# fc1's 192 channels split 128 and 64, with the tails on two partition halves, and the mixed layer's first transposes between fc1's two steps

## What was changed

fc1's input is laid out anew: 128 channels of all tokens on the 128 partitions, and the 64 tail channels with half of the tokens on partitions 0 to 63 and the other half on 64 to 127. An fc1 step takes four tiles instead of two: first a product of ones and the bias (rounded F32R value on one partition, its remainder on another) into each of two banks, then four tail matmuls of 64 partitions that alternate between the partition halves and the banks, then four matmuls of 128 partitions. The first two pairs of transposes move from slot 4 to slot 1, between the two steps, with their copies on ScalarE. A step waits for both evacuations of the step before it. The channel statistics become three passes of 128 partitions by 512 instead of four of 96 by 512; the product that averages channels to groups becomes four small ones; the bias is loaded four times and prepared on ScalarE and VectorE ahead of the first step.

```diff
...
-        gmean = sb("gmean", [CUT, CUT])
+        gmean = sb("gmean", [P, 2, 2, P])
         gmask = sb("gmask", [P, 2, GROUPS])
         ones = sb("ones", [P, P])
-        fc1_w = sb("fc1_w", [CUT + 1, 2, CE])
+        fc1_main = sb("fc1_main", [P, CE])
+        fc1_tail = sb("fc1_tail", [P, CE])
+        bias_raw = sb("bias_raw", [P, 2 * CE])
+        fc1_bias = sb("fc1_bias", [P, 2 * CE], F32R)
+        ones_r = sb("ones_r", [P, P], F32R)
...
-        xT = [sb(f"xT{r}", [CUT + 1, 2, S]) for r in range(COL_RING)]
+        xT = [sb(f"xT{r}", [P, S + HALF_S]) for r in range(COL_RING)]
         xs = [sb(f"xs{r}", [P, TILES, C]) for r in range(ROW_RING)]
-        bn1 = sb("bn1", [CUT, 2, 2, 6])
-        stat1 = sb("stat1", [CUT, 2, 2])
-        gstat1 = sb("gstat1", [CUT, 2, 2])
-        square1 = sb("square1", [CUT, 2])
-        var1 = sb("var1", [CUT, 2])
-        rstd1 = sb("rstd1", [CUT, 2])
-        shift1 = sb("shift1", [CUT, 2])
+        bn1 = sb("bn1", [P, 3, 6])
+        stat1 = sb("stat1", [P, 2, 2])
+        gstat1 = sb("gstat1", [P, 2, 2])
+        square1 = sb("square1", [P, 2])
+        var1 = sb("var1", [P, 2])
+        rstd1 = sb("rstd1", [P, 2])
+        shift1 = sb("shift1", [P, 2])
...
             load_cols(0)
             for dst, src in (
                 (gmean[:], group_mean),
-                (fc1_w[0:CUT, 0, :], fc1_cat[0:CUT]), (fc1_w[0:CUT, 1, :], fc1_cat[CUT:C]),
-                (fc1_w[CUT:CUT + 1, 1, 0:C], fc1_b),
-                (fc1_w[CUT:CUT + 1, 1, C:CE], router_b.rearrange("(a e) -> a e", a=1)),
+                (fc1_main[:], fc1_cat[0:P]), (fc1_tail[0:TAIL], fc1_cat[P:C]), (fc1_tail[TAIL:P], fc1_cat[P:C]),
                 (ident[:], identity), (gmask[:], group_mask),
             ):
                 sp.dma_start(dst, src).then_inc(first_in, 16)
+            sp.wait_ge(bias_cleared, 1)
+            for row in range(0, P, 32):
+                sp.dma_start(bias_raw[row:row + 1, :], fc1_bias2).then_inc(first_in, 16)
...
-            def fc1(i, p):
-                if p == 0:
+            def fc1(i, quad):
+
+                if quad == 0:
                     pe.wait_ge(xhat_ready, i + 1)
-
-                if PAIRS * i + p >= 2:
-                    pe.wait_ge(gelu_done, PAIRS * i + p - 1)
+                if i == 0 and quad == 0:
+                    pe.wait_ge(bias_ready, 1)
+
+                if PAIRS * i + 2 * quad >= 2:
+                    pe.wait_ge(gelu_done, PAIRS * i + 2 * quad)
                 cols = xT[i % COL_RING]
+                rows = [slice(TAIL * b, TAIL * b + TAIL) for b in range(2)]
+                for b in range(2):
+                    nc.tensor.matmul(f1_ps[b][:, 0:2 * CE], ones_r[rows[b], :], fc1_bias[rows[b], :],
+                                     start=True, stop=False)
                 for a in range(2):
-                    tile = slice(P * (2 * p + a), P * (2 * p + a) + P)
-                    nc.tensor.matmul(f1_out[p % 2][:, a, :], cols[0:CUT, 0, tile], fc1_w[0:CUT, 0, :],
-                                     start=True, stop=False)
-                    last = nc.tensor.matmul(f1_out[p % 2][:, a, :], cols[:, 1, tile], fc1_w[:, 1, :],
-                                            start=False, stop=True)
-                last.then_inc(fc1_done, 1)
+                    tile = slice(S + P * (2 * quad + a), S + P * (2 * quad + a) + P)
+                    for b in range(2):
+                        nc.tensor.matmul(f1_out[b][:, a, :], cols[rows[b], tile], fc1_tail[rows[b], :],
+                                         start=False, stop=False)
+                for b in range(2):
+                    for a in range(2):
+                        j = 4 * quad + 2 * b + a
+                        last = nc.tensor.matmul(f1_out[b][:, a, :], cols[:, P * j:P * j + P], fc1_main[:],
+                                                start=False, stop=a == 1)
+                    last.then_inc(fc1_done, 1)
 
             def group_norm1(i):
 
@@ -345,8 +364,11 @@
                     pe.wait_ge(x1_ready, PAIRS * (i - 3))
                 if i >= 1:
                     pe.wait_ge(gn1_read, i)
-                nc.tensor.matmul(gn1_out, gmean[:], stat1[:].rearrange("p g k -> p (g k)"),
-                                 start=True, stop=True).then_inc(gn1_done, 1)
+                for g in range(2):
+                    for part in range(2):
+                        last = nc.tensor.matmul(gn1_out[:, 2 * g:2 * g + 2], gmean[:, part, g, :], stat1[:, part, :],
+                                                start=part == 0, stop=part == 1)
+                last.then_inc(gn1_done, 1)
...
-                    if slot < 4 and 0 <= i < T:
-                        fc1(i, slot)
+                    if slot in (0, 2) and 0 <= i < T:
+                        fc1(i, slot // 2)
 
                     for image in {(-2, 5): [0], (0, 0): [1], (1, 0): [2]}.get((i, slot), [i + 2] if slot == 6 and 1 <= i < T - 2 else []):
                         group_norm1(image)
                     if 0 <= t < T:
-                        if slot == 4:
-                            if t == 0:
-                                pe.wait_ge(second_in, 16 * SECOND_LOADS)
+                        if slot == 1:
                             transposes(t, 0)
                             transposes(t, 1)
                         elif slot in (5, 6):
+                            if t == 0 and slot == 5:
+                                pe.wait_ge(second_in, 16 * SECOND_LOADS)
                             fc2(t, slot - 5)
                             transposes(t, slot - 3)
...
-                place = xT[i % COL_RING][0:CUT, g, :]
+                place = xT[i % COL_RING][:, S * g:S + HALF_S * g]
                 last = nc.scalar.activation(place, place, ACT.Identity, bias=shift1[:, g:g + 1],
...
+            nc.scalar.activation(ones_r[:], ones[:], ACT.Identity)
+            act.wait_ge(first_in, 16 * FIRST_LOADS)
+            nc.scalar.activation(fc1_bias[:], bias_raw[:], ACT.Identity).then_inc(bias_high, 1)
...
-                    if slot == 4 and 0 <= t < T:
+                    if slot == 1 and 0 <= t < T:
                         out_of_psum(t, 0)
+                        out_of_psum(t, 1)
                     if slot == 4 and 0 <= i < T:
                         act.wait_ge(shifted, i + 1)
                         nc.scalar.activation(tanh[:], shift[:], ACT.Tanh, scale=0.5).then_inc(tanh_ready, 1)
-                    if 4 <= slot <= 6 and 0 <= t < T:
+                    if 5 <= slot <= 6 and 0 <= t < T:
...
-                for h in range(2):
-                    half = slice(S // 2 * h, S // 2 * h + S // 2)
-                    last = nc.vector.bn_stats(bn1[:, g, h, :], cols[0:CUT, g, half])
+                for h in (0, 1) if g == 0 else (2,):
+                    last = nc.vector.bn_stats(bn1[:, h, :], cols[:, HALF_S * h:HALF_S * h + HALF_S])
...
+                    dve.wait_ge(bias_high, 1)
+                    for row in (32, 96):
+                        last = nc.vector.tensor_tensor(fc1_bias[row:row + 32, :], bias_raw[row:row + 32, :],
+                                                       fc1_bias[row:row + 32, :].bitcast(F32), ALU.subtract)
+                    last.then_inc(bias_ready, 1)
...
-            "x_cols": np.ascontiguousarray(turned.reshape(T, H * W, 2, CUT).transpose(0, 3, 2, 1)),
+            "x_cols": np.ascontiguousarray(np.concatenate([
+                turned[:, :, :, :P].transpose(0, 3, 1, 2).reshape(T, P, H * W),
+                turned[:, :, :, P:].reshape(T, TILES // 4, 2, 2, P, TAIL).transpose(0, 2, 5, 1, 3, 4)
+                .reshape(T, P, H * W // 2)], axis=2)),
...
```

More of the change, by code:

```diff
@@ L87, in gn2_slots, with spiking_moe_kernel @@
     return (4, 4, 7) if i < images else (5, 5, 7) if i == images else (0, 2, 3)
-def spiking_moe_kernel(nc, x_cols, x_rows, fc1_cat, fc1_b, router_b, fc2_rows, fc2_b, w1_t, b1, w2_t, b2,
+def spiking_moe_kernel(nc, x_cols, x_rows, fc1_cat, fc1_bias2, fc2_rows, fc2_b, w1_t, b1, w2_t, b2,
                        identity, group_mean, group_mask, out):
     P = 128
-    T, CUT, _, S = x_cols.shape
-    C = x_rows.shape[3]
-    TILES = S // P
+    T, _, TILES, C = x_rows.shape
+    S = TILES * P
     PAIRS = TILES // 2
     TAIL = C - P
-    E = router_b.shape[0]
+    HALF_S = S // 2
+    E = fc2_b.shape[0]
     HID = C // E
@@ L213, in spiking_moe_kernel @@
         f2_out = [b[:, 0:2 * C].rearrange("p (a c) -> p a c", a=2) for b in f2_ps]
-        gn1_out = f2_ps[1][0:CUT, 2 * C:2 * C + 4]
+        gn1_out = f2_ps[1][:, 2 * C:2 * C + 4]
         first_in = sem("first_in")
@@ L222, in spiking_moe_kernel @@
         ones_set = sem("ones_set")
+        bias_cleared = sem("bias_cleared")
+        bias_high = sem("bias_high")
+        bias_ready = sem("bias_ready")
         constants_set = sem("constants_set")
@@ L264, in spiking_moe_kernel @@
         dve_landed = sem("dve_landed")
-        FIRST_LOADS, SECOND_LOADS, WARM_UP = 7, 9, 12
```

(29 more changed lines are left out.)

## The program it belongs to

```python
# x: (32, 32, 32, 192), float32
n = group_norm(x, 32 groups)                    # over the pixels of an image
logits = n @ router_w.T + router_b              # 4 experts
top_w, top_idx = top_k(softmax(logits), 2)      # normalised: combine, (.., 4)
hmid = gelu(n @ fc1_w.T + fc1_b)                # 4 experts x 48 = 192 channels
x = x + (hmid * combine) @ fc2 + combine @ fc2_b
n = group_norm(x, 32 groups)
h = n @ W1.T + b1                               # 768
s1 = lif(h)                                     # leaky neurons over the images, in order
x = x + lif(s1 @ W2.T + b2)
```

## Where the time went without the edit

| What | Value |
|---|---|
| Median of 3 runs | 577.23 us |
| The profiled execution's own time | 579.19 us |
| Its span on the slowest core | 577.4 us |
| TensorE matmul / weight load busy | 558.7 us (97%) / 546.5 us (95%) |
| VectorE busy | 521.2 us (90%) |
| ScalarE busy | 367.8 us (64%) |
| GpSimd busy | 313.6 us (54%) |
| fc1 matmuls, two lines (512 records each) | 130.5 + 129.2 us busy |
| fc2 matmuls, two lines (512 records each) | 130.0 + 125.9 us busy |
| TensorE in the chain that ended last | 86% |

### Profiler output for the unedited kernel

One profiled execution on the slowest core, in us unless ns is written; L12 is line 12 of the kernel. 1 busy time (PEld: TensorE's weight loads), 2 busy tenths in 40 slices (PEclk: granted clock), 3 DMA queues, 4 the chain that ended last, 5 costly groups with the idle time before them and its releaser, 6 DMA issues.

```text
span 577.4 us, 12304 instructions; the slowest of 8 cores (571.1 to 577.4 us)
## 1 busy us (share of the span) xinstructions
PE 558.7 (97%) x3838; PEld 546.5 (95%) x3838; DVE 521.2 (90%) x1703; ACT 367.8 (64%) x927; POOL 313.6 (54%) x492
## 2 busy tenths in 40 slices
PE   6889999999999999999999999999999999999995
PEld 6779999999999999999999999999999999999895
DVE  5648899999999999999999999999999999979776
ACT  2456775777767576776757667775757777675641
POOL 1327746675555567655556766555566655555620
PEclk8779999999999999999999999999999999999998
DMA  8933334423234343313434331333434132121000
GB/s 219 211 86 111 110 110 111 124 64 83 90 110 124 111 124 87 98 51 111 124 110 124 108 105 36 103 118 109 124 110 125 58 80 98 55 69 62 9 8 20
DMA packets 15740, 56.18 MB, mean 97 GB/s; under 512 B 2743, under 2 KB 8252, under 8 KB 12604
## 3 DMA queue, kind: packets, MB, share of 16 engines
q1 hardware_dynamic: 15676, 55.40, 33.9%
HBM read 52.25 MB, written 3.15 MB: 96 GB/s over the span
## 4 chain that ended last, share of the span: by engine, by line
PE 86%; DVE 4%; SPq 3%; DMA 2%; issue 2%; POOL 1%; ACT 1%; POOLq 0%; DVEq 0%
PE f_ps L374 15%; PE f_ps L375 14%; PE f_ps L334 13%; PE f_ps L336 13%; PE lif_ps L420 9%; PE lif_ps L436 7%; PE t_ps L360 4%; PE t_ps L361 4%; SPq L305 2%; DMA xT<-x_cols 2%; PE misc_ps L385 2%; PE f_ps L420 2%; POOL mixed L954 1%; DVE bn L631 1%; PE misc_ps L394 1%
## 5 line engine op out<-in xcount | busy, mean ns | idle before, releaser
L954 POOL TENSOR_TENSOR mixed<-gelu,mixed 128x192 f32<-128x192 f32 x256 | 138.2, 572 | 27.1 <-DVE mixed L774 27.0
L334 PE MATMUL f_ps<-fc_w,xT 96*128 96x196 f32 x512 | 130.5, 336 | 3.9 <-ACT xT L511 2.2
L374 PE MATMUL f_ps<-fc_main,hT_main 128*128 128x192 f32 x512 | 130.0, 335 | 0.6 <-ACT hT_tail L522 0.3
L336 PE MATMUL f_ps<-fc_w,xT 97*128 97x196 f32 x512 | 129.2, 333 | 0.0
L375 PE MATMUL f_ps<-fc_tail,hT_tail 68*128 68x192 f32 x512 | 125.9, 327 | 0.0
L938 POOL TENSOR_TENSOR rstd<-var,minus_half 128x2 f32<-128x2 f32 x32 | 22.4, 701 | 187.4 <-DVE var L705 187.4
L334 PEld LDWEIGHTS f_ps<-fc_w,xT 96*128 96x128 f32 x512 | 90.9, 193 | 5.5 <-ACT gelu L506 2.8
L336 PEld LDWEIGHTS f_ps<-fc_w,xT 97*128 97x128 f32 x512 | 93.1, 193 | 0.0
L375 PEld LDWEIGHTS f_ps<-fc_tail,hT_tail 68*128 68x128 f32 x512 | 91.0, 191 | 0.0
L631 DVE BATCH_NORM_STATS2 bn<-xT 96x6 f32<-96x512 f32 x128 | 79.9, 676 | 11.0 <-DMA xT<-x_cols 11.0
L374 PEld LDWEIGHTS f_ps<-fc_main,hT_main 128*128 128x128 f32 x512 | 84.3, 191 | 4.1 <-issue 3.3
(11 more groups left out here) (103 smaller groups left out, 1131.6 us busy)
## 6 DMA issues: line engine op xcount, KB each, us to landing
xT<-x_cols SPq DMA_DIRECT2D x32, 768.0 KB, 7.4
xs<-x_rows SPq DMA_DIRECT2D x32, 768.0 KB, 4.8
out<-result SPq DMA_DIRECT2D x32, 96.0 KB, 4.3
w_raw<-w_t SPq DMA_DIRECT2D x1, 576.0 KB
u<-w_t SPq DMA_DIRECT2D x1, 384.0 KB
u<-w_t SPq DMA_DIRECT2D x2, 192.0 KB
fc_w<-fc_cat SPq DMA_DIRECT2D x2, 73.5 KB
fc_main<-fc_rows SPq DMA_DIRECT2D x1, 96.0 KB
```

Of the source, the lines that this page charges most:

```text
L334: nc.tensor.matmul(f1_out[p % 2][:, a, :], cols[0:CUT, 0, tile], fc1_w[0:CUT, 0, :], start=True, stop=False)
L336: last = nc.tensor.matmul(f1_out[p % 2][:, a, :], cols[:, 1, tile], fc1_w[:, 1, :], start=False, stop=True)
L374: nc.tensor.matmul(f2_out[p % 2][:, a, :], hT_main[:, tile], fc2_main[:], start=True, stop=False)
L954: last = nc.gpsimd.tensor_tensor(mixed[i % 2][:, j, 0:C].rearrange("p (e u) -> p e u", e=E), gelu[i % 2][:, j, :].rearrange("p (e u) -> p ...
```

## A guess before measuring

TensorE was taken as the bound, VectorE close behind; fc1's saving less group mean and switches left a net 0.15 to 0.6 us per image, 5 to 19 us over 32 images. Forecast 565 us, range 552 to 594.

## Measured

Run time went up by 3.8%.

The changed kernel takes 599.82 us (median of 4 runs, 598.69 to 601.34) against 577.82 us: a ratio of 1.0383, 95% interval 1.0349 to 1.0416. It is 22 us slower.

The account below looks back on a forecast made before the run.

Parts of the forecast that it names:

- The bound: Steady stretch: TensorE bounds with rows filling 17.35 of 17.35 us, VectorE at 17.17, so both must get lighter.
- Tails on two halves at the same time: fc1's 8 tails on 64 partitions: the saving hangs on both partition halves working at once, 1.33 to 1.67 us.
- the forecast's better case: fc1's tails: all passes meet in perfect pairs, 1.33 us per image.
- its other case: fc1's tails in order, two passes each: of eight passes only three pairs meet, 1.67 us per image.
- The strongest way to the other side: Halves run one after the other: fc1 6.04 us, 1.04 us more per image with group mean, about 610 us; slower 0.25.
- The price of fc1: fc1 per image: 5.33 us before, 4.35 to 4.7 us after, 0.65 to 1.0 us less.
- four switches: TensorE, between full and half array: may cost some 0.05 us each, four times an image.
- The price of the group mean: Group mean goes from one small matmul to four at 0.11 us each: 0.33 us back per image.
- The waits around the moved transposes: Second fc1 step needs both evacuations of the first; moved transposes and spiking matmuls between should cover that.
- Small gaps after the second step: After the second fc1 step, where the transposes used to stand: small gaps expected, no size given.
- Start: Bias setup: costs about a microsecond, once.
- The sum: All terms together: net saving of 0.15 to 0.6 us per image, over 32 images 5 to 19 us.

## Review

### Why the prediction was wrong

The forecast was 565 us, in a range of 552 to 594, and the kernel took 599.8 us against 577.8: slower, where faster was forecast. The main cause is the group mean, the product that averages the channel statistics. It went from one product to four, and these take 0.81 us an image of TensorE's line instead of 0.11, 0.70 us more. With one product, which leaves the tail channels' statistics out, and the rest of the change in place, the kernel took 586.9 us; four products in the kernel before made it 590.8 us. The second cause is a wait of the spiking layer's third part for ScalarE, in every second image; with that part one slot later the kernel took 589.3 us. With both undone it took 574.9 us, 0.65% under the kernel before. So little was won because the switches between half and full height took 0.76 us an image of what fc1 saved.

- **The bound.** The forecast had TensorE as the limit and VectorE close behind. That TensorE's line sets the time held: images lengthened by what was added to it. That VectorE stands close behind also held, and it mattered: without the three extra products every second image, the kind in which TensorE waits for VectorE's residual, gained only 0.21 us, and the other kind 0.67.
- **Tails on two halves at the same time.** Right. The condition on which the saving hung was met: the tails of a step take 0.75 us, and 1.42 us when all stand on one half. The difference is four passes of 0.166 us, so all eight passes meet in pairs. That is the forecast's better case, 0.67 us a step; its other case, three pairs and 0.83 us, did not occur, and the measured 0.75 us is 0.66 for the passes and 0.09 for the switch behind them. The Trainium skill, "TensorE: Matmul & The Clock Gate", Part 3, says that matmuls on different row groups of the array run at the same time; by that rule, the trace agrees, 0.75 against 1.42 us. The strongest way to the other side named the opposite, halves one after the other and 610 us; the time came near that, 599.8 us, for a wholly different reason.
- **The price of fc1, mis-sized by its switches.** The forecast was 4.35 to 4.7 us an image and 0.2 us for four switches, a saving of 0.45 to 0.8 us with these. The passes alone came to its lower end: 0.18 us for the bias, 0.66 for the tails and 1.33 for the full matmuls, 2.17 us a step, 4.34 an image. But a step took 2.55 us, 5.10 an image, 0.23 us less than 5.33. The other 0.76 us are the four switches, 0.19 us each, where 0.05 had been put down without a row for it. Into half height the gap is 0.09 us wider and the first pass takes 0.10 us longer, part of which may be the bias's other type; out of it the gap is 0.09 us wider and the first full pass takes 0.10 us longer. The Trainium skill, "TensorEngine Tiling (Array Packing)", Key Properties, says that changing the tiling mode drains the engine; the gaps agree with it.
- **The price of the group mean, the step that failed.** The forecast took 0.11 us for a product from one pair of starts, and so 0.33 us for three more. Measured were 0.70 us. An fp32 product is two passes. Of the single product's 0.11 us the first pass takes 0.03, behind a transpose, and the second 0.085; every further product costs two passes of the second kind. With weights of 128 columns such a pass takes 0.11 us, so three more products cost 6 x 0.11 = 0.67 us, and the larger weights add 0.03. The row behind the product could have warned: the fc2 matmul took 0.41 us from its start to the next (252.27 to 252.68, kernel before, core 5), not 0.33. The Trainium skill, "TensorE: Matmul & The Clock Gate", LDWEIGHTS, gives a weight load in ns as its columns divided by 1.2: an estimate of 107 ns for 128 and 80 ns for 96. By that rule, the trace agrees within 5 ns, with a pass every 112 and 85 ns.
- **The waits around the moved transposes, the other step that failed.** The second fc1 step was covered, as forecast. "Small gaps after the second step" was not sized and was not small: where transposes had stood between the spiking layer's second and third part, nothing covered ScalarE's copy out of the bank, 0.72 us in every second image. The order was in the source: the third part waits for the bank that the second part filled, and only the transposes stood between besides one product of 0.37 us.
- **Start.** The forecast had about a microsecond for the bias setup. The fourth group mean starts at 37.0 us on the slowest core, against 38.6 before, but the cores of the kernel before differ by 5 us; the medians of the eight cores are 37.0 against 35.1. So the start may have cost up to 2 us, and no run tells how much of it is the bias.
- **The sum.** The forecast's own terms, 0.65 to 1.0 us less 0.33 and 0.2, give 0.12 to 0.47 us an image, not the 0.15 to 0.6 that it wrote, so 4 to 15 us and not 5 to 19. In steady state two kinds of image alternate. Where the spiking layer's second matmuls run, an image went from 15.97 to 16.43 us: 0.70 more for the group mean, 0.23 less for fc1. Where its first matmuls run, it went from 17.22 to 18.07 us: 0.70 for the group mean and 0.72 for the wait, less 0.23 for the residual wait that the long group mean now hides (0.16 us of gap and 0.07 us of slower restart before), and less 0.35 from fc1's start to the small product behind the second spiking part. Of these 0.35 us, 0.12 go beyond fc1's own 0.23; they stand where the first spiking part now follows transposes and not fc1. That makes 0.84 against a measured 0.85. On the slowest core, from the sixth group mean to the last, 13 pairs of images took 452.4 us against 431.8, 20.6 us more: 13 x 1.31 = 17.0, 3.0 for five longer images of 18.67 us, and the rest mostly in the first of these images. The longer images come where VectorE's subtraction took 1.29 us instead of 0.41; why it did is open. The stretches before and behind differ by 3 us each, one shorter and one longer.

### What to carry to other kernels

Count passes and not multiply-adds: here a matmul that moved a few columns cost by the size of its weights, 0.11 us a pass for 128 columns and two passes in fp32, and splitting one small product into four ate what a better shape of the large matmuls saved. A product's price read from one pair of starts is not the price of the next one like it. When work is moved out of a place in a fixed order, look for the pair of neighbours that it kept apart, and check whether the second waits for an evacuation of the first; the price is in the start-to-start times, not only in the record of the wait. And halves of the array do overlap, in fp32 too, but every switch between half and full height cost 0.19 us here, so what counts is also how seldom a kernel switches.

### What the runs showed of the hardware that was not expected

- Narrow passes are spaced by the size of their weights: passes of two moving columns stood 0.11 us apart with weights of 128 columns and 0.085 us apart with 96.
- Eight fp32 passes of 64 partitions that alternate between the two halves went in four pairs: 0.75 us with the switch behind them, against 1.42 us on one half.
- A switch between half and full height cost 0.19 us each way, half of it as a gap and half in the first pass behind it.
- Added work can be half free: six more narrow passes in the kernel before cost 0.52 us in one kind of image and 0.28 us in the other, where a wait for VectorE took in the rest.
- The same one-line move of the third spiking part made one order of the kernel 10.5 us faster and the other 13 us slower.
